# Four 32-token blocks to an expert tile, with the weight copies shared by two engines, in a one-core transformer tower

**Profile.** The page is one execution under the profiler, slowest core; times in us unless marked ns, Lnnn a source line. Parts: engine busy times, 40 slices in busy tenths (PEclk is TensorE's granted clock), DMA queues, the critical chain, the costliest instruction groups (busy, mean ns, idle before and its releaser), DMA issues.

```text
span 378.2 us, 8634 instructions
## 1 busy us (share of the span) xinstructions
PE 336.9 (89%) x3180; PEld 218.6 (58%) x3194; DVE 257.6 (68%) x740; ACT 161.0 (43%) x300; POOL 200.0 (53%) x191
## 2 busy tenths in 40 slices
PE   8999698799899999899999725999999999999970
PEld 3545566576677776577776412455655566556640
DVE  7688766855979799986677777666656655665520
ACT  2556244524466655466555220333434343333320
POOL 5778741785476741045101356456676667666321
PEclk9999699956999999999999977999999999999996
DMA  3436920325629780453333480593211221122100
GB/s 79 116 87 178 302 74 1 76 45 102 158 34 216 184 205 18 148 166 86 107 100 91 131 247 21 135 298 97 56 54 48 54 59 54 42 54 60 30 3 0
DMA packets 35066, 37.96 MB, mean 100 GB/s; under 512 B 6214, under 2 KB 32531, under 8 KB 35022
## 3 DMA queue, kind: packets, MB, share of 16 engines
q1 hardware_dynamic: 25680, 24.20, 22.2%
q0 software_dynamic: 8768, 12.63, 15.1%
q10 hardware_dynamic: 576, 0.59, 0.5%
HBM read 30.97 MB, written 7.21 MB: 101 GB/s over the span
## 4 chain that ended last, share of the span: by engine, by line
PE 66%; DVE 19%; issue 5%; DMA 4%; ACT 2%; POOL 1%; DVEq 0%; POOLq 0%; ACTq 0%
PE psum L1500 12%; PE psum L1479 8%; PE psum L1243 6%; PE psum L1457 6%; PE psum L1244 5%; PE psum L1484 5%; PE psum L1491 4%; PE psum L1299 4%; PE psum L1380 3%; PE psum L1313 3%; DMA shared<-token_rows,blk_token 3%; DVE small L844 2%; PE psum L1471 1%; PE psum L1237 1%; PE psum L1452 1%
## 5 line engine op out<-in xcount | busy, mean ns | idle before, releaser
L1188 DVE COPY shared<-weights 128x1152 f32 x96 | 69.2, 765 | 10.5 <-issue 10.3
L529 POOL DMA_INDIRECT tower_out<-shared,oidx x24 | 36.2, 1508 | 35.9 <-DVE shared L1202 33.3
L1500 PE MATMUL psum<-shared 128*64 128x192 f32 x576 | 52.1, 330 | 0.9 <-ACT shared L722 0.9
L1500 PEld LDWEIGHTS psum<-shared 128*64 128x64 f32 x576 | 39.2, 137 | 19.4 <-issue 13.8
L1202 DVE SCALAR_TENSOR_TENSOR shared<-psum,shared 128x192 f32<-128x192 f32 x24 | 10.0, 418 | 46.1 <-PE psum L1500 46.1
L1479 PE MATMUL psum<-shared 128*64 128x384 f32 x192 | 36.3, 499 | 0.5 <-ACT shared L714 0.5
L718 ACT ACTIVATE shared<-psum 128x768 f32<-128x768 f32 x24 | 19.5, 812 | 36.4 <-PE psum L1484 36.4
L1243 PE MATMUL psum<-shared,weights 96*128 96x192 f32 (+1 forms) x96 | 33.5, 432 | 0.7 <-ACT weights L581 0.7
L925 DVE TENSOR_REDUCE guard<-psum 128x12 bf16<-128x1536 f32 x16 | 28.1, 1755 | 7.5 <-PE psum L1299 7.5
L522 POOL DMA_INDIRECT shared<-token_rows,blk_token x24 | 26.2, 1093 | 11.3 <-issue 6.0
L437 POOL TENSOR_TENSOR small<-small,mhalf 128x2 f32<-128x2 f32 x16 | 12.1, 758 | 36.9 <-DVE small L852 36.8
(11 more groups left out here) (197 smaller groups left out, 700.6 us busy)
## 6 DMA issues: line engine op xcount, KB each, us to landing
weights<-in_wo SPq DMA_DIRECT2D x16, 576.0 KB, 6.9
weights<-in_wi SPq DMA_DIRECT2D x32, 192.0 KB, 4.4
weights<-in_wi SPq DMA_DIRECT2D x32, 96.0 KB, 4.6
token_rows<-shared SPq DMA_DIRECT2D x14, 192.5 KB, 2.6
tower_out<-shared SPq DMA_DIRECT2D x14, 96.0 KB, 2.9
token_rows<-shared ACTq DMA_DIRECT2D x2, 192.5 KB, 3.2
blk_token<-expert_lists,blk_entry POOLq DMA_INDIRECT x24, 2.4
shared<-token_rows,blk_token POOLq DMA_INDIRECT x24, 3.4
```

The lines of the kernel that those rows point to most:

```text
L529: G.indirect_dma_start(out=out, out_offset=bass.IndirectOffsetOnAxis(ap=oidx[q % 2][:, :], axis=0), in_=res[q % 2], in_offset=None, bounds ...
L1188: V.tensor_copy(w_now[q % 2][k][:, lo:hi], weights[:, bass.ds(at[k] + lo, hi - lo)]).then_inc(sem(("wi_now", "wo_now")[part]), 1)
L1500: last = T.matmul(psum[q % 2][k * BT:(k + 1) * BT, 3, 0:D], hidT[:, c * P + k * BT:c * P + (k + 1) * BT], w_now[q % 2][k][:, WI_COLS + c * ...
```

**Starting point.**

- median of three runs: 377.9 us (377.55 to 379.37)
- the profiled execution: its time, its span: 379.93 us, 378.2 us
- mean granted TensorE clock: 0.946 of full
- PE busy: 336.9 us, 89% of the span
- DVE busy: 257.6 us, 68%
- POOL busy: 200.0 us, 53%
- ACT busy: 161.0 us, 43%

**Reference program.**

```python
normed = x * rsqrt(mean(x*x) + 1e-6) * ln_w
probs  = softmax(normed @ w_router);  expert = argmax(probs)
h      = relu(expert_in @ wi[expert])          # 192 -> 768
y      = h @ wo[expert]                        # 768 -> 192
out    = x + max(probs) * where(routed, y, normed)
```

**Modification.** Blocks have 32 tokens instead of 64, and a tile has four of them: 2048 / 32 + 16 = 80 blocks in 20 tiles. A block's matmuls use 32 array columns. There are four `w_now` places instead of two sets of two, so one set only: the `wi` copies of tile q wait for `hidden(q-1)`, the `wo` copies for `output(q-1)`. DVE copies the weights of blocks 0 to 2, and ACT those of block 3, reading its column itself. The columns are read one tile further ahead, between the `wi` and the `wo` copies. In the new order DVE does, for each q, `wi` copies of q+1, `columns(q+2)`, `wo` copies of q, `result(q-1)`; ACT does the column and the `wi` copy of q+1, `gT`, `hidT`, the `wo` copy of q, relu. The plan's tables move from the shared array into the place of expert 12, and the `wo` copies of tile 0 go ahead of the plan's last ten steps. SP starts expert 12 when the rows of tile 0 have landed and the plan has made its 19 steps, then 14 and 15 when the rows of tile 1 have landed. A tile waits for the arena experts below 4q+4.

```diff
-BT = P // 2
+NB = 4
+BT = P // NB
-NTILE = NBLK // 2
+NTILE = NBLK // NB
-        w_now = [[share_b(WCOL) for _ in range(2)] for _ in range(2)]
+        w_now = [share_b(WCOL) for _ in range(NB)]
-        plan = shared[:, 5888:6288]
+        plan_room = carver(weights, 12 * WCOL, 13 * WCOL)
+        plan = plan_room(400)
...
-            sp.wait_ge(sem("rows2"), 16)
-            for e in (12, NE - 2, NE - 1):
-                load_expert(e)
+            sp.wait_ge(sem("rows0"), 16)
+            sp.wait_ge(sem("plan"), N_PLAN)
+            load_expert(12)
+            sp.wait_ge(sem("rows1"), 16)
+            load_expert(NE - 2)
+            load_expert(NE - 1)
...
+            def take_last(q, part):
+                lo, hi = ((0, WI_COLS), (WI_COLS, WCOL))[part]
+                freed(act, sem(("b_hid", "b_y")[part]), q)
+                for e in range(max(NB * q, ARENA_FIRST), min(NB * q + NB, NE)):
+                    act.wait_ge(sem(f"weights{e}"), 80)
+                S.copy(w_now[NB - 1][:, lo:hi], weights[:, bass.ds(last_at[q % 2] + lo, hi - lo)]).then_inc(
+                    sem(("wi_last", "wo_last")[part]), 1)
+            def last_column(q):
+                return act.value_load(blk_col[(NB - 1) * BT:(NB - 1) * BT + 1, q:q + 1], min_val=0, max_val=(NE - 1) * WCOL)
+            last_at = [last_column(0), None]
+            take_last(0, 0)
+            take_last(0, 1)
             turn_rows(0)
             relu(0)
             for q in range(NTILE):
                 if q + 1 < NTILE:
+                    last_at[(q + 1) % 2] = last_column(q + 1)
+                    take_last(q + 1, 0)
                     turn_rows(q + 1)
                 turn_hid(q)
+                if q >= 1:
+                    take_last(q, 1)
                 if q + 1 < NTILE:
                     relu(q + 1)
...
-            def take_weights(q, part):
+            def take_weights(q, part, blocks):
-                if q >= 2:
-                    dve.wait_ge(sem(("b_hid", "b_y")[part]), q - 1)
-                for e in range(max(2 * q, ARENA_FIRST), min(2 * q + 2, NE)):
+                freed(dve, sem(("b_hid", "b_y")[part]), q)
+                for e in range(max(NB * q, ARENA_FIRST), min(NB * q + NB, NE)):
                     dve.wait_ge(sem(f"weights{e}"), 80)
-                for k in range(2):
-                    V.tensor_copy(w_now[q % 2][k][:, lo:hi], weights[:, bass.ds(at[k] + lo, hi - lo)]).then_inc(
+                for k in blocks:
+                    V.tensor_copy(w_now[k][:, lo:hi], weights[:, bass.ds(at[q % 3][k] + lo, hi - lo)]).then_inc(
...
-            at = columns(0)
-            take_weights(0, 0)
+            at = [columns(0), None, None]
+            take_weights(0, 0, (0, 1, 2))
+            at[1] = columns(1)
+            take_weights(0, 1, (0, 1, 2))
...
-            take_weights(0, 1)
             for q in range(NTILE):
                 if q + 1 < NTILE:
-                    at = columns(q + 1)
-                    take_weights(q + 1, 0)
+                    take_weights(q + 1, 0, (0, 1, 2))
+                if q + 2 < NTILE:
+                    at[(q + 2) % 3] = columns(q + 2)
                 if q >= 1:
+                    take_weights(q, 1, (0, 1, 2))
                     result(q - 1)
-                if q + 1 < NTILE:
-                    take_weights(q + 1, 1)
...
             def hidden(q):
                 pe.wait_ge(sem("gT"), q + 1)
-                pe.wait_ge(sem("wi_now"), 2 * q + 2)
+                pe.wait_ge(sem("wi_now"), (NB - 1) * (q + 1))
+                pe.wait_ge(sem("wi_last"), q + 1)
                 for b in range(2):
-                    for k in range(2):
+                    for k in range(NB):
```

More of the change, by code:

```diff
@@ L67, in tower_kernel @@
 def tower_kernel(nc, t, out):
-    assert NBLK == 48 and NTILE == 24
+    assert NBLK == 80 and NTILE == 20
     ctx = ExitStack()
@@ L132, in tower_kernel @@
         bases = share_a(NSEQ * NE).rearrange("p (n e) -> p n e", e=NE)
-        rank_a, rank_b, rank_c = (share_a(8 * NE).rearrange("p (n e) -> p n e", e=NE) for _ in range(3))
+        rank_a = share_a(8 * NE).rearrange("p (n e) -> p n e", e=NE)
+        rank_b = share_a(8 * SPLIT).rearrange("p (n k) -> p n k", k=SPLIT)
         chosen = share_a(2 * P)[:, 0:8 * NE // 2].bitcast(BF16).rearrange("p (n e) -> p n e", e=NE)
@@ L275, in tower_kernel @@
         RANK_STEPS = 11
+        N_PLAN = 19
         block = ctx.enter_context(nc.Block())
@@ L828, in constants @@
                 V.tensor_scalar(low_half[:, :], token_iota[:, 0:1], float(BT), None, ALU.is_ge).then_inc(sem("halves"), 1)
-                dve.wait_ge(sem("halves"), 1)
+                for k in range(1, NB - 1):
+                    dve.wait_ge(sem("halves"), k)
+                    V.scalar_tensor_tensor(low_half[:, :], token_iota[:, 0:1], float((k + 1) * BT), low_half[:, :], ALU.is_ge, ALU.add).then_inc(sem("halves"), 1)
+                dve.wait_ge(sem("halves"), NB - 1)
                 V.scalar_tensor_tensor(half_pos[:, :], low_half[:, :], -float(BT), token_iota[:, 0:1], ALU.mult, ALU.add).then_inc(sem("halves"), 1)
@@ L1155, in _ @@
             dve.wait_ge(sem("bases"), NSEQ + 1)
-            dve.wait_ge(sem("halves"), 6)
-            big, big2 = (shared[:, 4608 + 512 * k:4608 + 512 * k + NTILE * NE].rearrange("p (j e) -> p j e", e=NE) for k in range(2))
+            dve.wait_ge(sem("halves"), 8)
+            big, big2 = (plan_room(NTILE * NE).rearrange("p (j e) -> p j e", e=NE) for k in range(2))
             nb, cum, spare = (cols(plan, a, NE) for a in (16, 32, 48))
             nth, ej, within, length, late = (cols(plan, 112 + 32 * a, NTILE) for a in range(5))
-            over_k = shared[:, 5632:5632 + NE * SPLIT].rearrange("p (e k) -> p e k", k=SPLIT)
+            over_k = plan_room(NE * SPLIT).rearrange("p (e k) -> p e k", k=SPLIT)
             def over(v):
@@ L1178, in _ @@
             V.tensor_scalar(blk_col[:, :], ej, float(WCOL), None, ALU.mult).then_inc(sem("blk_col"), 1)
[L1180 removed]
+            def take_weights(q, part, blocks):
                 lo, hi = ((0, WI_COLS), (WI_COLS, WCOL))[part]
[L1183 to L1185 removed]
+                freed(dve, sem(("b_hid", "b_y")[part]), q)
+                for e in range(max(NB * q, ARENA_FIRST), min(NB * q + NB, NE)):
                     dve.wait_ge(sem(f"weights{e}"), 80)
[L1187 to L1188 removed]
+                for k in blocks:
+                    V.tensor_copy(w_now[k][:, lo:hi], weights[:, bass.ds(at[q % 3][k] + lo, hi - lo)]).then_inc(
                         sem(("wi_now", "wo_now")[part]), 1)
             def columns(q):
[L1192 removed]
+                return [dve.value_load(blk_col[k * BT:k * BT + 1, q:q + 1], min_val=0, max_val=(NE - 1) * WCOL) for k in range(NB - 1)]
             def result(q):
@@ L1218, in _ @@
             planned(V.tensor_scalar(blk_pen[:, :], within, BIG, None, ALU.mult))
-            take_weights(0, 1)
+            assert steps[0] == N_PLAN
             for q in range(NTILE):
                 if q + 1 < NTILE:
-                    at = columns(q + 1)
-                    take_weights(q + 1, 0)
+                    take_weights(q + 1, 0, (0, 1, 2))
+                if q + 2 < NTILE:
+                    at[(q + 2) % 3] = columns(q + 2)
                 if q >= 1:
+                    take_weights(q, 1, (0, 1, 2))
                     result(q - 1)
-                if q + 1 < NTILE:
-                    take_weights(q + 1, 1)
             result(NTILE - 1)
@@ L1475, in hidden @@
                 pe.wait_ge(sem("gT"), q + 1)
-                pe.wait_ge(sem("wi_now"), 2 * q + 2)
+                pe.wait_ge(sem("wi_now"), (NB - 1) * (q + 1))
+                pe.wait_ge(sem("wi_last"), q + 1)
                 for b in range(2):
-                    for k in range(2):
+                    for k in range(NB):
                         T.matmul(hid_ps[k * BT:(k + 1) * BT, b, :], gT[:, b * P + k * BT:b * P + (k + 1) * BT],
-                                 w_now[q % 2][k][:, b * WI2:(b + 1) * WI2], start=True, stop=False)
+                                 w_now[k][:, b * WI2:(b + 1) * WI2], start=True, stop=False)
                 for b in range(2):
-                    for k in range(2):
+                    for k in range(NB):
                         at = (1 - b) * P + k * BT
                         last = T.matmul(hid_ps[k * BT:(k + 1) * BT, b, :], gT[REST[b], at:at + BT],
-                                        w_now[q % 2][k][REST[b], FF:WI_COLS], start=False, stop=True)
+                                        w_now[k][REST[b], FF:WI_COLS], start=False, stop=True)
                 last.then_inc(sem("b_hid"), 1)
@@ L1495, in output @@
                 pe.wait_ge(sem("hidT"), q + 1)
-                pe.wait_ge(sem("wo_now"), 2 * q + 2)
+                pe.wait_ge(sem("wo_now"), (NB - 1) * (q + 1))
+                pe.wait_ge(sem("wo_last"), q + 1)
                 freed(pe, sem("res"), q - 1)
                 for c in range(FC):
```

(4 more changed lines are left out.)

8 lines of the change are left out of this document (5 added, 3 removed).

**Forecast.** PE was taken to bound the tiles. Stall +6.6, clock +2.0, tiles -20.3, end +1.15 and small items +0.2 make -10.3 us on a 378.2 us span; carried to the median, 367.6 us, range 363.5 to 374.

**Effect.** New time over old: 0.9703, so faster.

The changed kernel takes 367.3 us in the median of five runs (366.38 to 369.72), against 378.22 for the kernel before in runs beside it. The ratio is 0.9703, with a 95% interval of 0.9667 to 0.9739: 3% faster. The forecast was 367.6 us.

What follows compares the result with a forecast made beforehand.

Steps and rivals of the forecast that it cites:

- Tiles: Expert tiles on PE: 15 tiles at 5.45 us in place of 102.06 us, so -20.3 us.
- the bound's 0.64 us: Second wi step, eight places not running side by side: upper bound of +0.64 us a tile, 377.2 us; chance 0.05.
- DVE's round: DVE's copies, column reads, index and result in a tile: 5.3 us, just below PE's 5.42.
- Copies stretch: Rival: POOL's and DVE's work get in each other's way, a tile takes 5.8 us, total 372.9 us; chance 0.20.
- POOL is shut out: Rival: POOL makes no DMA while DVE copies, a tile takes 7.1 us, total 392 us; chance 0.08.
- The stall: Before tile 3, waiting for the late expert loads: 4.7 us of idle PE, tile 4's start 6.6 us late.
- such a DMA landed 6.7 us later: Landing of the last expert load, 6.7 us after its issue (5.5 to 8.1): at 255.75, between 254.5 and 257.2.
- The clock: Behind the stall, PE's clock falls to 1.2 GHz for some 6.8 us: +2.0 us, bounds nothing and 3.4.
- The idle 4.7 us should do the same: PE's idle time before tile 3 should drop its clock, as an earlier mostly idle 2 us did.
- The end: Last wo matmuls also wait for ACT's wo copy behind hidT: +1.15 us.

Runs made afterwards that it cites:

- three runs with a slower DVE: Changed kernel with a fourth column read on DVE (375.65 us), all copies on DVE (389.09 us), or column reads moved behind the result (391.59 us).
- the latest loads: Changed kernel with experts 12, 14 and 15 loaded only after tile 2's rows landed and the plan was made: 369.63 us.
- the reads after the result: Changed kernel with DVE reading tile q+1's columns behind the result, just ahead of its wi copies, no longer a tile ahead: 391.59 us.
- one more read: Changed kernel with a fourth, unused column read on DVE in each tile: 375.65 us.
- the plan first: Changed kernel with the plan's last ten steps back ahead of tile 0's wo copies: 366.33 us.
- 26 extra matmuls: Changed kernel with 26 unused bf16 matmuls on PE ahead of tile 3's wi matmuls: 367.48 us.

**Why the prediction was right.**

In spans, the profiled executions differ by 10.2 us (378.2 to 368.0); the sum said 10.3. The mechanism was the one forecast: PE bounds the tiles, four of them are gone, and a stall before tile 3 and a longer end give part of it back. The sizes of the terms are another matter.

- **Tiles.** Forecast 15 tiles at 5.45 in place of 19 at 5.37, -20.3 us. Measured 80.4 us in place of 102.06, -21.7. The four blocks run side by side, and the second `wi` step with eight places does too (0.81 us): nothing of the bound's 0.64 us is there.
- **DVE's round.** Forecast 5.3 us, 0.1 below PE's 5.42. The traces show 5.15 where DVE doesn't wait for PE, 0.2 below PE's 5.36. Two of the three reads came out at the price read from the kernel before; for the third the load took 0.31 us and not 0.52. Such loads, one in three reads and two in four, would take 0.2 and 0.4 us from the sums, and so account for most of the 0.3 us by which all three runs with a slower DVE fall short of them.
- **Copies stretch, or POOL is shut out.** Neither came. The groups by line of the changed kernel from 268 to 348 us:

```profile
L1218 DVE COPY shared<-weights 128x1152 f32 x91 | 65.0, 768 | 7.4 <-issue 7.4
L747 ACT COPY shared<-weights 128x1152 f32 x30 | 34.6, 1154 | 0.0
L536 POOL DMA_INDIRECT tower_out<-shared,oidx x15 | 21.1, 1405 | 18.3 <-DVE shared L1232 13.6 <-issue 4.7
```

A DVE copy has a mean of 768 ns and the scatter 1405 ns; from 268 to 348 us of the kernel before these were 764 and 1602. ACT's copy is 1.154 us; forecast 1.15. A scatter inside six copies in a row, and one while DVE stood idle:

```profile
344.68 4.22 DVE L1218 COPY shared<-weights 128x1152 f32 x6
345.57 1.41 POOL L536 DMA_INDIRECT tower_out<-shared,oidx  x1 [2.67 <-DVE shared L1232]
350.33 1.00 POOL L536 DMA_INDIRECT tower_out<-shared,oidx  x1 [3.34 <-DVE shared L1232]
```

The Trainium skill's page "SBUF — State Buffer", section "SBUF: two separate sides", says that GpSimd is locked out and cannot write descriptors during such copies. For a whole row of copies that does not hold here: POOL's three DMAs a tile went on beside 4.3 us of copies in 5.36. Whether POOL waits for the end of the one copy that is under way, which would be some of the 0.4 us by which the first scatter is the longer, no run here shows.

- **The stall.** Forecast: loads from 240.2, last landing at 255.75, tile 3 at 258.0. Measured 239.69, 258.0 and 260.43. The start was right; the step that failed is "such a DMA landed 6.7 us later". 6.7 is the median of five `wo` loads, but the one that counts is the last, issued at 249.75, and in that same trace it landed after 8.1 us. In the changed kernel it took 8.7, and in the other traces in which expert 15 is loaded last between 6.4 and 9.8. So in the profiled execution the stall was mis-sized by 2.4 us. The median of the five runs is 2.4 us below the profiled one, so the stall may usually be nearer to the forecast; only this one was seen.
- **The clock.** Forecast 2.0 us behind the stall, and the fall itself came as forecast: the clock fell 3.7 us into the stall and stayed down for 6.8 us. What was mis-sized is the work under it. The sum had PE at work in 4 of those 6.8 us; the stall was longer, and PE worked in 2.9. The slow `wi` matmuls lost 1.35 us (2.79 against 1.50, and 0.94 against 0.88 for the 64-row ones), of which 0.6 lay over the wait for the `wo` copies, which costs that much with a full clock and which I had not seen. 0.7 us is left. With the latest loads the clock was back only at about 266.7, and the cost was 1.7 us (7.69 - 5.97). "The idle 4.7 us should do the same" was no more than likely, since the length alone does not tell. In the three stalls longer than 4.7 us (7.61, 8.62 and 5.90, the last with the reads after the result) the clock fell while PE still stood. But with one more read it fell with 2.50 us of idle PE, in an execution that had another idle stretch (2.78 us, before 242.43) and a fallen clock behind it shortly before, and with the plan first it held through 3.49.
- **The end.** Forecast +1.15 for ACT's copy. The last `wo` matmuls came 1.23 us later after H(19) (7.34 against 6.11), and in the profiled execution took 1.3 us more at the low clock, a term that I had not. From the last scatter's start to the end of the span it was 1.0 us shorter (8.4 against 9.4 us). That is not the change: in all other traces, the kernel before with 20 tiles included, it is 8.3 to 8.4, so the profiled execution of the kernel before had 1.0 us too much there.

So the total is right to 0.3 us partly by luck, because terms cancelled: tiles 1.4 us better than forecast; up to H(4) 1.3 us worse in the profiled execution (9.9 against 8.6); from H(19) to the end 0.2 us worse (1.6 against 1.35), and this last would be 1.2 without the odd 1.0 us in the kernel before.

**What to carry to other kernels.**

When work moves to fewer, fuller tiles, price the tile by the engine that bounds it, then ask of every other engine how long its round is against the new tile, sequencer work included: here DVE had 0.2 us of slack, ACT's two copies were the difference between 3% faster and 3% slower, and the place of three register reads was worth 1.5 us a tile. For a load that everything waits for, take the landing time of that load and not the median of its kind. And ask of every late load which tile needs it now: fewer tiles mean that the last weights are wanted sooner, and the wait that holds back their load has to be looked at again.

**What the runs showed that was not expected.**

A column read on DVE is 0.6 to 0.8 us of sequencer time. Three of them a tile cost nothing behind three queued copies, since DVE's round stayed below PE's; one more made the tile 0.49 us longer, and the same three behind the result 1.5. In a stage whose DMA engines are all busy, the time from the first issue to the use of the last of 15 loads scattered from 16.0 to 19.0 us between executions of almost the same kernel. While the loads ran, PE also stopped in the middle of a group of matmuls for nothing that the profile shows, in four runs (0.63, 0.35, 1.14 and 1.48 us) and each time at about 251 us, after 12 records of tile 1's `wo` matmuls. The longest, in the run with 26 extra matmuls:

```profile
252.53 1.82 PE L1534 MATMUL psum<-shared 128*32 128x192 f32 x36 [1.48 <-issue]
```

In the changed kernel such a stop would lie inside the stall. Its cause is open. So is what decides whether the clock falls in an idle stretch: it held through 3.49 us with the plan first and fell after 2.50 with one more read, as the next row of each one's timeline shows (the second matmul group is the longer by the half clock), and in the kernel before it fell with as little.

```profile
258.03 1.50 PE L1512 MATMUL psum<-shared 128*32 128x384 f32 x16 [3.49 <-DVE shared L1218]
```

```profile
258.46 2.72 PE L1512 MATMUL psum<-shared 128*32 128x384 f32 x16 [2.50 <-DVE shared L1218]
```
